# Ternary weights: 16-bit integers between the two operations, in the weights' own place

## What was changed

The first ternary operation writes 16-bit instead of 32-bit integers, and not over the staging buffer but into the weights' buffer, seen through a second name with an integer type. The second operation reads them there and writes bf16 to the same place. The load of the next piece into a staging buffer now waits for the first operation of the second half, not for the second.

```diff
@@ -9,7 +9,7 @@
 
 F32 = mybir.dt.float32
 BF16 = mybir.dt.bfloat16
-I32 = mybir.dt.int32
+I16 = mybir.dt.int16
 AF = mybir.ActivationFunctionType
 ALU = mybir.AluOpType
 AX = mybir.AxisListType.X
@@ -176,8 +176,8 @@
     pT = [at(f"pT{i}", 2048, BF16, 112 + 4 * i) for i in range(2)]
     bck = at("bck", TALL, F32, 120)
     wq = [at(f"wq{i}", 2048, BF16, 128 + 4 * i) for i in range(6)]
+    wqn = [at(f"wqn{i}", 2048, I16, 128 + 4 * i) for i in range(6)]
     ws = [at(f"ws{i}", 2048, F32, 152 + 8 * i) for i in range(3)]
-    wi = [at(f"wi{i}", 2048, I32, 152 + 8 * i) for i in range(3)]
     ss = [at(f"ss{i}", 2048, F32, 176 + 8 * i) for i in range(2)]
     os_ = [at(f"os{i}", NT * 256, BF16, 192 + 4 * i) for i in range(2)]
     xkb = (64, 72, 80, 88, 128, 136, 192, 96)
@@ -188,6 +188,7 @@
     xq1T = at("xq1T", C, BF16, 148)
     xf = [at(f"xf{t}", C, BF16, 4 * t) for t in range(NT)]
     wr = [at(f"wr{i}", CC * 512, BF16, 32 + 16 * i) for i in range(2)]
+    wrn = [at(f"wrn{i}", CC * 512, I16, 32 + 16 * i) for i in range(2)]
     ql = [at(f"ql{i}", C, BF16, 64 + 4 * i) for i in range(2)]
     qy = [at(f"qy{i}", C, F32, 72 + 8 * i) for i in range(2)]
     qq = [at(f"qq{i}", C, BF16, 88 + 4 * i) for i in range(2)]
@@ -203,6 +204,7 @@
     b2s = [at(f"b2s{i}", 512, F32, 56 + 2 * i) for i in range(2)]
     ao = [at(f"ao{i}", 512, F32, 176 + 2 * i) for i in range(8)]
     w2q = [at(f"w2q{i}", 2048, BF16, 32 + 4 * i) for i in range(4)]
+    w2n = [at(f"w2n{i}", 2048, I16, 32 + 4 * i) for i in range(4)]
 
     def hq_at(q, t):
         if q == 1:
@@ -299,13 +301,14 @@
             return wp[n - NA - N1, :, :]
         return w2[n - NA - N1 - NPJ, :, :]
 
-    def piece_dst(n, lo, hi):
+    def piece_dst(n, lo, hi, rounded=False):
+
         if n < NA:
-            return wq[n % 6][:, lo:hi]
+            return (wqn if rounded else wq)[n % 6][:, lo:hi]
         if n < NA + N1 + NPJ:
             f, k = divmod(n - NA, 4)
-            return wr[f % 2][:, k * 2048 + lo:k * 2048 + hi]
-        return w2q[(n - NA - N1 - NPJ) % 4][:, lo:hi]
+            return (wrn if rounded else wr)[f % 2][:, k * 2048 + lo:k * 2048 + hi]
+        return (w2n if rounded else w2q)[(n - NA - N1 - NPJ) % 4][:, lo:hi]
 
     with nc.Block() as block:
 
@@ -326,7 +329,7 @@
                 if n < 3:
                     s.wait_ge(a_sum.sem, a_sum.at(45 + n))
                 else:
-                    s.wait_ge(v_tern.sem, v_tern.at((n - 3, 1)))
+                    s.wait_ge(v_tern.sem, v_tern.at(("read", n - 3, 1)))
                 s.dma_start(out=ws[n % 3][:, :], in_=piece_src(n)).then_inc(ld_w.sem(n), 16)
 
             for n in range(NA):
@@ -509,9 +512,9 @@
                         v.wait_ge(p_w2.sem, p_w2.at(m - 4))
                 if h == 0:
                     v.wait_ge(ld_w.sem(n), ld_w.full(n))
-                near = wi[n % 3][:, lo:hi]
+                near = piece_dst(n, lo, hi, True)
                 v.tensor_scalar(near, ws[n % 3][:, lo:hi], wsc[:, 4 + col:5 + col], 1.0, ALU.mult,
-                                ALU.min).then_inc(v_tern.sem, v_tern.up())
+                                ALU.min).then_inc(v_tern.sem, v_tern.up(("read", n, h)))
                 v.wait_ge(v_tern.sem, v_tern.n)
                 v.tensor_scalar(piece_dst(n, lo, hi), near, -1.0, None,
                                 ALU.max).then_inc(v_tern.sem, v_tern.up((n, h)))
```

## What the kernel has to compute

```python
def _weight_quant(w):                       # attention; the feed-forward part does the same
    s = 1.0 / jnp.clip(jnp.mean(jnp.abs(w)), 1e-05)
    return jnp.clip(jnp.round(w * s), -1.0, 1.0) / s
...
# x: (4, 2048, 2048), w_qkv: (6144, 2048), w_proj: (2048, 2048), w1: (8192, 2048), w2: (2048, 8192)
xn = _layernorm(x)
attn = softmax(causal(q @ k.T * SCALE)) @ v         # q, k, v = bitlinear(xn, w_qkv), 16 heads
y1 = bitlinear(attn, w_proj)
h = gelu(bitlinear(layernorm(xn), w1) + b1)
y2 = bitlinear(layernorm(h), w2) + b2
return x + y1 + y2
```

## The kernel as it stood

| | |
|---|---|
| time, median of 3 runs | 2262.15 us (2260.16 to 2266.23) |
| the profiled execution: time, span | 2266.05 us, 2264.5 us |
| spans of the 8 cores | 2248.9 to 2264.5 us |
| mean granted TensorE clock | 0.927 to 0.931 on all cores |
| busy: TensorE, VectorE, ScalarE, GpSimd | 1907.1, 1385.8, 1069.7, 393.0 us |
| DMA | 527.84 MB, 233 GB/s mean |

### Profiler output for the unedited kernel

How to read it: one execution, slowest core, us unless ns; L and a number is a source line. 1 busy time by engine, 2 the same in 40 slices (tenths; PEclk the granted TensorE clock), 3 DMA queues, 4 the chain that set the end, 5 groups by cost and what they waited for, 6 DMA issues and landing times.

```text
span 2264.5 us, 35955 instructions; the slowest of 8 cores (2248.9 to 2264.5 us)
## 1 busy us (share of the span) xinstructions
PE 1907.1 (84%) x11992; PEld 1064.4 (47%) x11992; DVE 1385.8 (61%) x2247; ACT 1069.7 (47%) x1621; POOL 393.0 (17%) x544
## 2 busy tenths in 40 slices
PE   1221679999999999997589999999898979999997
PEld 0211255756567574755344444444354434444443
DVE  5993336655566556554638888878866354746472
ACT  4987246666666665766645545444388300000000
POOL 0100000010110101101012222222122331414140
PEclk9555799999999999998689999999999989999998
DMA  9989776777667766667846655565799786666561
GB/s 314 327 280 313 237 257 206 243 249 242 233 228 256 254 232 233 215 223 248 304 150 205 197 195 214 202 204 203 228 307 321 235 294 205 208 194 220 196 213 37
DMA packets 90020, 527.84 MB, mean 233 GB/s; under 512 B 12528, under 2 KB 12784, under 8 KB 38640
## 3 DMA queue, kind: packets, MB, share of 16 engines
q1 hardware_dynamic: 38448, 264.42, 34.6%
q0 software_dynamic: 46784, 244.35, 31.8%
q10 hardware_dynamic: 4608, 16.78, 2.7%
HBM read 475.17 MB, written 50.33 MB: 232 GB/s over the span
## 4 chain that ended last, share of the span: by engine, by line
PE 62%; DMA 15%; DVE 10%; issue 7%; ACT 4%; SPq 0%; DVEq 0%; POOL 0%; ACTq 0%; POOLq 0%
PE bk L1270 18%; PE bk L1228 14%; PE ac L1098 9%; PE ac L1113 8%; DMA ss<-w 6%; PE ac L1106 4%; PE bk L1246 3%; DMA ws<-wa 3%; PE tp L1146 2%; PE op L1159 2%; PE sp L1133 2%; DMA ws<-w 2%; DMA ql<-h_d 2%; ACT ss L866 1%; DMA ql<-o_d 1%
## 5 line engine op out<-in xcount | busy, mean ns | idle before, releaser
L1270 PE MATMUL bk<-w2q,hqT 128*128 128x512 bf16 x2048 | 451.8, 382 | 21.0 <-DVE w2q L516 14.6
L1228 PE MATMUL bk<-wr,xf 128*128 128x512 bf16 x2048 | 445.8, 380 | 6.2 <-DVE wr L516 5.2
L513 DVE TENSOR_SCALAR wi<-ws,wsc 128x1024 int32<-128x1024 f32 x384 | 312.1, 813 | 192.4 <-PE bk L1270 137.8
L866 ACT ACTIVATE ss<-ss 128x2048 f32<-128x2048 f32 x162 | 309.1, 1908 | 89.9 <-DMA ss<-w 79.4
L1270 PEld LDWEIGHTS bk<-w2q,hqT 128*128 128x128 bf16 x2048 | 201.4, 99 | 271.0 <-issue 36.5
L1228 PEld LDWEIGHTS bk<-wr,xf 128*128 128x128 bf16 x2048 | 199.9, 98 | 248.1 <-issue 10.6
L940 ACT ACTIVATE pr<-sp,nb,qs 128x2048 bf16<-128x2048 f32 (+7 forms) x128 | 167.7, 1310 | 195.1 <-DVE nb L693 191.7
L690 DVE TENSOR_REDUCE mx<-sp 128x1 f32<-128x2048 f32 (+7 forms) x128 | 173.8, 1358 | 129.1 <-PE sp L1134 128.5
L1113 PE MATMUL ac<-wq,xqT 128*128 128x256 bf16 x2048 | 237.7, 277 | 15.1 <-ACT vv L922 15.1
L1098 PE MATMUL ac<-xqT,wq 128*128 128x512 bf16 x1024 | 235.8, 387 | 5.8 <-DVE wq L516 3.3
L1113 PEld LDWEIGHTS ac<-wq,xqT 128*128 128x128 bf16 x2048 | 201.2, 99 | 42.2 <-issue 16.8
(11 more groups left out here) (139 smaller groups left out, 2097.9 us busy)
## 6 DMA issues: line engine op xcount, KB each, us to landing
ss<-w POOLq DMA_DIRECT2D x128, 1024.0 KB, 6.8
ws<-w SPq DMA_DIRECT2D x128, 1024.0 KB, 6.3
ws<-wa SPq DMA_DIRECT2D x78, 1024.0 KB, 9.8
ss<-wa SPq DMA_DIRECT2D x18, 1024.0 KB, 13.8
xs<-x_all POOLq DMA_DIRECT2D x16, 1024.0 KB, 15.5
ss<-wp POOLq DMA_DIRECT2D x16, 1024.0 KB, 6.7
h_d<-hr POOLq DMA_DIRECT2D x128, 128.0 KB, 3.0
ws<-wp SPq DMA_DIRECT2D x16, 1024.0 KB, 7.5
```

What stands on the lines that cost most here:

```text
L513: v.tensor_scalar(near, ws[n % 3][:, lo:hi], wsc[:, 4 + col:5 + col], 1.0, ALU.mult, ALU.min).then_inc(v_tern.sem, v_tern.up())
L866: a.activation(buf[:, :], buf[:, :], AF.Abs, accum_out=cs[:, n:n + 1]).then_inc(a_sum.sem, a_sum.up(n))
L1228: m = te.matmul(bk[u % 6][:, :], xf[t][:, cc * P:(cc + 1) * P], wr[f % 2][:, cc * 512:(cc + 1) * 512], start=(cc == 0), stop=(cc == CC - 1))
L1270: m = te.matmul(bk[t][:, :], hqT[q][t][:, (fc % 16) * P:(fc % 16 + 1) * P], w2q[n % 4][:, e * 512:(e + 1) * 512], start=(fc == 0), stop=(f ...
```

## Timing with the edit

Run time stayed within half a per cent, down by 0.33%.

Measured in 12 runs each on the same chip, the changed kernel takes 2260.02 us (median) and the kernel before 2266.8 us. The ratio of the two is 0.9967, with a 95% interval of 0.9955 to 0.9980; applied to the 2262.15 us of before it is 2254.7 us, 7.5 us less. A few runs on either side show a lower granted clock on one die and are left out of every ratio. The profiled execution of the changed kernel took 2259.77 us (span 2258.2 us, granted clock 0.926 to 0.932).

A forecast was written before the change was run, and what follows sets the result against it. The prediction took TensorE to bound the stages in which the ternary operations run. It counted 3 us from waits for weights and 2 from waits for the exponential: 2262 less 5 is 2257 us, range 2243 to 2268.

The forecast's parts named there:

- The likeliest case: Whole kernel: time stays within 0.3% of before, chance 0.47; faster by over 0.3% had 0.40.
- the sum: Whole kernel: 3 us from TensorE's waits for weights and 2 from those for the exponential, 5 us together.
- The two operations: VectorE's ternary halves: first keeps about 0.81 us, second falls from 0.70 to 0.42, about 104 us busy time over 384 halves.
- what a wait is worth: TensorE's waits for w2q (2) and wr (4): each shortens by at most 0.54 us, 3 us together.
- The exponential: TensorE's 27 waits for the exponential, 54.5 us: at most 0.27 us off each, 7 us, of which 2 counted.
- The earlier release: Staging buffers: released one second operation earlier, 0.7 us; counted as nothing, since most stages do not wait for loads.
- The way to slower: First operation about 0.5 us longer, VectorE full in w1, ending near 2285 us; slower by over 0.3% had chance 0.13.

## Afterwards

### Why the forecast was right, and which of its steps were not

**The outcome and its main cause.** The change made the kernel 0.33% faster (ratio 0.9967, 0.9955 to 0.9980). The larger part is in the w1 stage, 455.1 to 450.9 us. There VectorE had no room: in the eight blocks in which it takes a maximum, its work, together with its wait for the load of a row block of the attention output, took 29.44 us a block where TensorE needs 28.56. The 0.27 us saved on each of a block's eight ternary halves makes room for that wait. Three runs show it. With those loads issued earlier and the ternary step as before, w1 falls to 450.9 us just the same; with that and the change together it stays at 451.4; and with VectorE's time made 0.3 us longer per half than before, release still early, it rises to 464.2. TensorE's wait for weights accounts for 3.3 of the 4.2 us; the other 0.9 were not traced.

**Time, range and direction.** Forecast were 2257 us, 5 less than before, in a range of 2243 to 2268. Measured were 2260.02 us beside 2266.8 of the kernel before; the ratio stands for 7.5 us. Time and direction were right. The likeliest case was given as within 0.3%; the ratio lies just outside it, and its interval lies on both sides of that line. That the sum came so close is in part luck: of its 5 us, 2 were counted for waits that did not shorten, and of the 7.4 us between the profiled spans 2.9 lie in a stretch that it did not name.

**The two operations.** It was said that the first keeps its time and that the second falls to an estimated 0.42 us. The first took 747 ns in w1 before and after, the second 428 to 431 outside w2. VectorE's busy time fell from 1385.8 to 1280.8 us, 105 us (101 on the mean of the cores), against 104 forecast. The Trainium skill, page "VectorE: DVE Perf Modes", section "The perf-mode tier table (the rule you actually need)", gives `tensor_scalar` in SBUF twice the rate on 16-bit floats that it has on 32-bit ones; the trace is in line with it for 16-bit integers in and bf16 out, 427 ns in w1 in place of 694 for 32-bit integers in, at the same 1024 elements.

**The step that failed: what a wait is worth.** On the profiled core TensorE waited for weights 14.6 us in two waits in w2 (w2q) and 5.2 us in four in w1 (wr). The forecast took at most 0.54 us, the saving on the two halves of a piece, off each of the six, 3 us together. That fits a wait in which one piece is late by its own making. In w2 nothing speaks against it, though nothing shows it: the wait for w2q went from 15.7 to 14.2 us (mean of the cores), but it was also 14.8 with a half made longer than before, and the stage kept its time, 489.5 and 489.0 us. In w1 the wait was the end of a backlog that had grown over blocks of eight halves each. Taking 2.2 us off each block did not shorten it but ended it: 3.3 us on the mean of the cores became 0, and w1 lost 4.2. The forecast had a row that bears on it, VectorE busy 167 of 200 us, and read it as room, except for the case that the kernel gets slower. But between the first and the last of the eight maxima VectorE was idle only 28.8 of 206.1 us (mean of the cores), and 17.5 of these were the wait for loads, in which it did none of the work queued behind.

**The exponential.** In attention TensorE waits for the exponential, 54.5 us on the profiled core, of which 2 us were counted as gained. The mean of the cores went from 49.8 to 50.5: nothing.

**The earlier release.** The next load into a staging buffer may start one ternary operation sooner; this was counted as nothing. With the later release put back alone w1 took 451.5 us and the kernel 2259.02: in w1 the early release is worth at most 0.5 us, and in the whole time no loss can be measured.

**What the forecast did not see.** The stretch from the first ternary operation to the first row maximum fell from 88.7 to 85.8 us. The kernels with the short ternary half, whatever else differs, took 85.8 to 86.9 there; those with a half of the old length or a longer one took 87.6 to 88.7. That speaks for VectorE's time, for between 1 and 2 us. The changed kernel with the loads for w1 issued earlier does the same as the changed one up to there and took 86.8, so that 1.0 us is scatter. How the rest is divided between the shorter operation and the loads that start earlier was not settled.

**The way to slower.** The strongest case for slower was that 16-bit output halves the rate of the first operation. It did not come about: that operation kept its 747 ns. What it would have done was of the right kind: 0.5 us more per half was to fill VectorE's queue and end near 2285 us, 23 more than before. Padding that made a half 0.3 us longer than before cost 9.1 us of w1, and a ratio of 1.0053, some 12 us; 0.5 us was not run.

### What to carry to other kernels

An engine that keeps its order has as its load per block its work and the waits that stand in its queue. Where that comes near or over the block time of the engine that bounds the stage, add up both per block before you price a saving; a saving then pays until the backlog is gone and, in this kernel's w1, nothing after that (450.9 us with either remedy, 451.4 with both). The same time may be had more cheaply by issuing the awaited load earlier: moving one issue by half a block gave w1 all that the faster ternary step gave it.

### What was unexpected in the hardware

GpSimd and VectorE get in each other's way, in both directions. The issue of a store by GpSimd in w1 took 695 ns on the mean before, and 541 after (of before and after, GpSimd by line):

```profile
L404 POOL DMA_DIRECT2D h_d<-hr x128 | 88.9, 695 | 357.0 <-ACT hr L967 352.6 <-issue 4.4
```

```profile
L407 POOL DMA_DIRECT2D h_d<-hr x128 | 69.2, 541 | 371.0 <-ACT hr L970 366.6 <-issue 4.4
```

In the kernel before, 896 of the 1024 issues of the eight cores began while a second ternary operation ran and took 716 ns on the mean; the others took 540 to 547. The length of that operation is not the whole cause: with one small operation put in front of it, it also takes 427 ns, and the issue 707 on the mean. Which operation holds the issue up was not settled.

In w2, where GpSimd adds tensors, single second operations of VectorE take up to 2.14 us after the change. On the profiled core the 93 of 128 that ran beside no GpSimd instruction took 0.43 us each, and 24 of the 25 that ran beside its additions 1.29 us or more. The Trainium skill, page "SBUF — State Buffer", section "Who interferes with whom", says that the two engines share a pair of ports to SBUF as an exclusive lock, which a copy or `tensor_scalar` in a two-port mode can hold. The trace agrees with blocking in both directions, with the numbers above; that it is a lock on ports no run here shows.
